# Attention's reciprocal as a logarithm, an exponential and a Newton step, with new orders on every engine

### What is the reference?

```python
def _aft_local(emb, wq, bq, wk, bk, wv, bv, wo, bo, pos_bias):
    q, k, v = emb @ wq + bq, emb @ wk + bk, emb @ wv + bv
    mask = (jnp.abs(idx[:, None] - idx[None, :]) < S)          # S = 64
    w = pos_bias * mask
    ek = jnp.exp(k - jnp.max(k, axis=1, keepdims=True))
    ew = jnp.exp(w - jnp.max(w, axis=1, keepdims=True))
    num = jnp.einsum('tj,bjd->btd', ew, ek * v)
    den = jnp.einsum('tj,bjd->btd', ew, ek)
    return (jax.nn.sigmoid(q) * num / den) @ wo + bo

def _L0_xattn_ref(x, pos_encod, ...):
    emb = x + pos_encod
    a = _layer_norm(_aft_local(emb, ...) + emb, gamma, beta)
    return _layer_norm(relu(a @ w1 + b1) @ w2 + b2 + a, gamma, beta)

def _L0_ffn_ref(x, w_gate, w_up, w_down):       # inputs to 8 bits, weights to -1, 0, 1
    return _bitlinear(silu(_bitlinear(x, w_gate)) * _bitlinear(x, w_up), w_down)

x = x + jnp.tanh(g_xattn[0]) * _L0_xattn_ref(_layernorm(x), ctx_1024, ...)
x = x + jnp.tanh(g_ffn[0]) * _L0_ffn_ref(_layernorm(x), w_gate, w_up, w_down)
```

### What does the change do?

The denominator's reciprocal is no longer one VectorE instruction. ScalarE writes the logarithm of the denominator to `et` and then exp(-logarithm) in place, which is an approximate reciprocal r. VectorE puts -r * den back in the denominator's bank (`defect`), GpSimd multiplies the gated numerator by r (`over_den`), and VectorE's last step multiplies it by (2 - r * den). The tables are loaded by hand, at 25 places. The lists of all engines and of the DMA queue are in a new order, and so is the assignment of PSUM banks; a few semaphores are merged.

```diff
+            def over_den(b, h):                                  # GpSimd
+                wait(pool, yn_ok, b, h + 1)
+                wait(pool, rden_ok, b, h + 1)
+                pool.tensor_tensor(th[:, h, :], th[:, h, :], et[:, h, :], ALU.mult).then_inc(yr_ok.sem, 1)
...
+            def log_den(b, h):                                   # ScalarE
+                wait(act, den_ps, b, h + 1)
+                wait(act, eT_ps, b, NT)
+                nc.scalar.activation(et[:, h, :], bank(b, "den", h), ACT.Ln).then_inc(lden_ok.sem, 1)
+            def exp_den(b, h):
+                wait(act, lden_ok, b, h + 1)
+                nc.scalar.activation(et[:, h, :], et[:, h, :], ACT.Exp, scale=-1.0).then_inc(rden_ok.sem, 1)
+            def tables(name):
+                nc.scalar.preload_act_table_set(name)
...
-            def inverse(b, h):                                   # VectorE
-                wait(dve, den_ps, b, h + 1)
-                nc.vector.reciprocal(bank(b, "den", h), bank(b, "den", h)).then_inc(rden_ok.sem, 1)
+            def defect(b, h):
+                wait(dve, rden_ok, b, h + 1)
+                nc.vector.scalar_tensor_tensor(bank(b, "den", h), et[:, h, :], -1.0, bank(b, "den", h),
+                                               ALU.mult, ALU.mult).then_inc(defect_ok.sem, 1)
...
             def divided(b, h):
-                wait(dve, yn_ok, b, h + 1)
-                wait(dve, rden_ok, b, h + 1)
-                nc.vector.tensor_tensor(bank(b, "den", h), bank(b, "den", h), th[:, h, :], ALU.mult).then_inc(y_ok.sem, 1)
+                wait(dve, yr_ok, b, h + 1)
+                wait(dve, defect_ok, b, h + 1)
+                nc.vector.scalar_tensor_tensor(bank(b, "den", h), bank(b, "den", h), 2.0, th[:, h, :],
+                                               ALU.add, ALU.mult).then_inc(y_ok.sem, 1)
```

The order of the DMA queue at the start, and TensorE's order where the first batch of the last two enters the quantised part:

```diff
             fetch_x(0, 0)
+            fetch_x(0, 1)
             fetch_ctx(0, 0)
-            fetch_x(0, 1)
+            fetch_ctx(0, 1)
+            fetch_wk()
             fetch_positions(0)
-            fetch_ctx(0, 1)
+            fetch_wqo()
             fetch_wv()
-            fetch_wk()
...
             xq_rows(6, 0)
+            hidden(7, 0, 1, HALF[1])
+            hidden(7, 1, 1, HALF[1])
+            gate(6, 0)
             feed_pair(7, 7, 0)
+            up(6, 0)
+            hidden(7, 2, 1, HALF[1])
+            gate(6, 1)
+            hidden(7, 3, 1, HALF[1])
+            up(6, 1)
...
             feed_pair(7, 0, 1)
+            hidden(7, 6, 1, HALF[1])
             feed_pair(7, 1, 1)
-            gate(6, 0)
...
+            hq_rows(6, 0)
             feed_pair(7, 4, 1)
             feed_pair(7, 5, 1)
             feed_pair(7, 6, 1)
             feed_pair(7, 7, 1)
-            gate(6, 1)
-            up(6, 1)
             xq_rows(6, 1)
```

More of the change, by code:

```diff
@@ L48 @@
 BANK = {
[L49 to L53, removed]
@@ L950, in exp_keys @@
                 wait(act, eT_ps, b, j + 1 - NT)
+                wait(act, y_ok, b, h - 1)
                 wait(act, sums_ok, b, 0)
@@ L1216, in _ @@
             emb_upper(3, 0)
+            emb_upper(3, 1)
+            token_quantise(0, 1)
+            xq_whole(0, 1)
+            bit_whole(2)
+            tables("silu_and_others")
+            silu(0, 0)
+            silu(0, 1)
+            normalise(1, 2, 0)
+            normalise(1, 2, 1)
+            half_sigmoid(3, 0)
+            product_scales(0, 1)
+            silu(0, 2)
+            hq_whole(0, 0)
+            half_sigmoid(3, 1)
             quantise(0, 1)
-            hq_whole(0, 0)
-            emb_upper(3, 1)
-            silu(0, 2)
             silu(0, 3)
+            normalise_tile(2, 0)
+            normalise_tile(2, 1)
+            normalise_tile(2, 2)
+            tables("natural_log_exp_and_others")
             exp_keys(3, 0, 0)
@@ L1258, in _ @@
+            silu(1, 0)
             hidden_upper(2, 3)
             hidden_whole(2, 3)
+            y_upper(3, 0)
+            y_upper(3, 1)
+            silu(1, 1)
+            normalise(1, 3, 1)
             hidden_upper(2, 4)
+            hidden_whole(2, 4)
+            normalise(4, 0, 0)
+            token_quantise(1, 1)
+            xq_whole(1, 1)
             hidden_upper(2, 5)
-            hidden_whole(2, 4)
+            hidden_upper(2, 6)
+            normalise(4, 0, 1)
             hidden_whole(2, 5)
-            normalise(4, 0, 0)
@@ L1265, in _ @@
-            y_upper(3, 1)
-            product_scales(1, 0)
-            silu(1, 0)
-            normalise(4, 0, 1)
-            normalise(1, 3, 1)
-            silu(1, 1)
+            hidden_whole(2, 6)
+            hq_whole(1, 0)
+            hidden_upper(2, 7)
+            hidden_whole(2, 7)
+            product_scales(1, 1)
+            silu(1, 2)
+            normalise_tile(3, 0)
+            normalise_tile(3, 1)
             emb_upper(4, 0)
             emb_upper(4, 1)
-            product_scales(1, 1)
@@ L1415, in _ @@
             exp_keys(6, 3, 1)
+            e_upper(6, 0)
+            e_upper(6, 1)
+            tables("silu_and_others")
+            silu(3, 2)
             half_sigmoid(6, 0)
             half_sigmoid(6, 1)
-            silu(3, 3)
-            e_upper(6, 0)
             tile_sums(6)
-            e_upper(6, 1)
             e_upper(6, 2)
             e_upper(6, 3)
-            hq_whole(3, 2)
+            hq_whole(3, 0)
+            quantise(3, 1)
+            silu(3, 3)
             normalise_tile(5, 0)
@@ L1504, in _ @@
             hidden_whole(6, 3)
-            normalise(5, 3, 0)
+            tables("natural_log_exp_and_others")
+            log_den(7, 0)
+            log_den(7, 1)
+            product_scales(5, 0)
+            exp_den(7, 0)
+            exp_den(7, 1)
+            tables("silu_and_others")
+            silu(5, 0)
+            silu(5, 1)
+            y_upper(7, 0)
+            y_upper(7, 1)
             hidden_upper(6, 4)
+            hidden_whole(6, 4)
+            normalise(5, 3, 1)
+            token_quantise(5, 1)
+            xq_whole(5, 1)
             hidden_upper(6, 5)
-            hidden_whole(6, 4)
             hidden_whole(6, 5)
-            token_quantise(5, 0)
-            y_upper(7, 1)
             hidden_upper(6, 6)
-            xq_whole(5, 0)
             hidden_whole(6, 6)
@@ L2046, in _ @@
             e_lower(2, 1)
-            hidden_lower(1, 1)
             e_lower(2, 2)
             e_lower(2, 3)
+            hidden_lower(1, 0)
+            hidden_lower(1, 1)
+            tile_stats(0, 3, 2)
+            hidden_lower(1, 2)
+            tile_stats(0, 3, 3)
+            mean_variance(0, 3, 1)
+            hidden_lower(1, 3)
+            hidden_lower(1, 4)
             token_max(0, 0)
-            bit_clip(1)
+            sum_lower(2)
+            gated(2, 0)
+            gated(2, 1)
@@ L2064, in _ @@
-            gated(2, 1)
             divided(2, 1)
-            hidden_lower(1, 4)
-            product(0, 0)
+            hidden_lower(1, 6)
+            hidden_lower(1, 7)
             y_lower(2, 0)
             y_lower(2, 1)
+            emb_lower(3, 0)
+            emb_lower(3, 1)
+            second_residual(1, 0)
+            second_residual(1, 1)
+            tile_stats(1, 2, 0)
+            tile_stats(1, 2, 1)
+            tile_stats(1, 2, 2)
+            tile_stats(1, 2, 3)
+            mean_variance(1, 2, 0)
@@ L2070, in _ @@
+            mean_variance(1, 2, 1)
+            first_residual(2, 0)
+            tile_stats(2, 1, 0)
+            product(0, 0)
             product_max(0, 0)
+            product(0, 1)
             scale_floor(0, 0)
-            hidden_lower(1, 5)
+            product_max(0, 1)
             scale_inverse(0, 0)
-            hidden_lower(1, 6)
-            product(0, 1)
-            hidden_lower(1, 7)
-            product_max(0, 1)
             scale_factor(0, 0)
+            tile_stats(2, 1, 1)
@@ L2105, in _ @@
-            scale_inverse(0, 2)
+            scale_factor(0, 2)
+            product(0, 3)
             weighted(3, 0, 0)
-            tile_stats(1, 2, 3)
+            weighted(3, 0, 1)
+            weighted(3, 1, 0)
+            scale_out(0, 1)
+            weighted(3, 1, 1)
             output(0, 0)
-            weighted(3, 0, 1)
-            tile_stats(2, 1, 1)
-            weighted(3, 1, 0)
-            weighted(3, 1, 1)
             weighted(3, 2, 0)
@@ L2150, in _ @@
+            defect(3, 0)
+            defect(3, 1)
             divided(3, 0)
+            divided(3, 1)
+            output(0, 2)
+            hidden_lower(2, 3)
             scale_out(0, 3)
-            token_scales(1, 0)
-            output(0, 2)
             output(0, 3)
-            inverse(3, 1)
-            hidden_lower(2, 3)
-            divided(3, 1)
+            product(1, 0)
+            product_max(1, 0)
+            y_lower(3, 0)
+            mean_variance(4, 0, 0)
             tile_stats(1, 3, 2)
-            y_lower(3, 0)
@@ L2180, in _ @@
-            tile_stats(5, 0, 0)
-            scale_inverse(1, 0)
```

(290 more changed lines are left out.)

1916 lines of the change are left out of this document (898 added, 1018 removed), and 20 rows, old and new, of the table BANK.

### Where does the old version spend its time?

One profiled execution on the slowest core, in us unless ns is written; L12 is line 12 of the kernel. 1 busy time (PEld: TensorE's weight loads), 2 busy tenths in 40 slices (PEclk: granted clock), 3 DMA queues, 4 the chain that ended last, 5 costly groups with the idle time before them and its releaser, 6 DMA issues. The chain is left out here.

```text
span 472.3 us, 10276 instructions
## 1 busy us (share of the span) xinstructions
PE 456.7 (97%) x3096; PEld 385.2 (82%) x3096; DVE 418.8 (89%) x1061; ACT 367.6 (78%) x700; POOL 267.4 (57%) x409
## 2 busy tenths in 40 slices
PE   8899999999999999999999999999999999999795
PEld 8688979888779887789878888788887889799453
DVE  7899997999899888978999889999898998977995
ACT  2755789998856887897669877787786868988974
POOL 7234693595127574373934875465945557469842
PEclk9999999999999999999999999999999999999999
DMA  6571260304440223202144430251511130332001
GB/s 208 147 249 44 92 223 22 68 3 78 101 111 12 59 62 112 53 23 57 34 112 70 68 119 6 46 99 26 124 23 36 26 111 12 52 76 67 0 24 67
DMA packets 64005, 34.48 MB, mean 73 GB/s; under 512 B 41937, under 2 KB 63441, under 8 KB 63953
## 3 DMA queue, kind: packets, MB, share of 16 engines
q1 hardware_dynamic: 62848, 33.83, 28.7%
q10 hardware_dynamic: 1104, 0.00, 0.1%
HBM read 20.20 MB, written 4.19 MB: 52 GB/s over the span
## 5 line engine op out<-in xcount | busy, mean ns | idle before, releaser
L2740 PE MATMUL ps<-w_hi,h_hi 128*128 128x256 f32 x256 | 73.7, 288 | 0.0
L2740 PE MATMUL ps<-w_lo,h_hi 128*128 128x256 f32 x256 | 71.3, 278 | 0.0
L2740 PE MATMUL ps<-w_hi,h_lo 128*128 128x256 f32 x256 | 71.2, 278 | 0.0
L996 ACT ACTIVATE h_hi<-ps,cols 128x512 fp32r<-128x512 f32 (+1 forms) x72 | 45.6, 641 | 16.8 <-PE ps L2740 14.4
L2740 PE MATMUL ps<-n1T_hi,w_hi 128*128 128x512 f32 (+1 forms) x144 | 55.9, 388 | 1.2 <-DVE n1T_lo L1775 0.7
L1746 DVE RECIPROCAL ps<-ps 128x512 f32<-128x512 f32 x16 | 53.5, 3352 | 0.0
L2740 PE MATMUL ps<-n1T_hi,w_lo 128*128 128x512 f32 (+1 forms) x144 | 52.9, 367 | 0.0
L2740 PE MATMUL ps<-n1T_lo,w_hi 128*128 128x512 f32 (+1 forms) x144 | 52.8, 367 | 0.0
L572 POOL TENSOR_TENSOR mv<-mv,cols 128x2 f32<-128x2 f32 x64 | 13.5, 211 | 67.7 <-DVE mv L1699 67.5
L1781 DVE TENSOR_TENSOR h_lo<-ps,h_hi 128x512 fp32r<-128x512 f32 (+1 forms) x72 | 43.2, 622 | 8.6 <-ACT ps L1001 8.5
L2740 PEld LDWEIGHTS ps<-w_hi,h_hi 128*128 128x128 f32 x256 | 48.2, 188 | 1.7 <-issue 0.2
(11 more groups left out here) (194 smaller groups left out, 1453.2 us busy)
## 6 DMA issues: line engine op xcount, KB each, us to landing
x_in<-in_x_dram SPq DMA_DIRECT2D x16, 256.0 KB, 3.0
emb<-in_ctx_dram SPq DMA_DIRECT2D x16, 256.0 KB, 3.2
work<-in_x_dram SPq DMA_DIRECT2D x8, 512.0 KB, 4.0
out_dram<-work SPq DMA_DIRECT2D x16, 256.0 KB, 2.3
work<-in_L_xattn_w_dram SPq DMA_DIRECT2D x2, 1024.0 KB, 7.6
work<-in_L_ffn_w_gate_dram SPq DMA_DIRECT2D x1, 1024.0 KB, 5.7
work<-in_L_ffn_w_up_dram SPq DMA_DIRECT2D x1, 1024.0 KB, 5.6
place_c<-in_L_ffn_w_down_dram SPq DMA_DIRECT2D x1, 1024.0 KB, 7.6
```

Of the source, the lines that this page charges most:

```text
L996: nc.scalar.activation(h_hi[:, m % RING, c], h_bank(b, m, p)[:, c], ACT.Relu, bias=b1_col[:, m:m + 1]).then_inc(h_hi_ok.sem, 1)
L2740: last = nc.tensor.matmul(dst, lhsT, rhs, start=(i == 0 and not begun), stop=(i == n - 1 and ends))
```

### How long did it take before?

| | before |
|---|---|
| median of three runs | 475.49 us |
| profiled execution, its own time | 474.36 us |
| its span | 472.3 us |
| instructions | 10276 |
| ScalarE table loads (three groups: 6, 5 and 1) | 12 |
| VectorE idle time on ScalarE's relu before `h_lo` | 8.5 us in 10 waits |
| GpSimd work in TensorE's path, longest wait | 1.2 us |
| granted TensorE clock | 1.00 in all but the last 13 us (0.97 there) |

### What was expected?

TensorE was taken to bound the kernel, busy for 456.7 of 472.3 us. Middle waits (under 3 us), head (perhaps 1 us) and tail (1 to 3 us) took 4 us off in sum: 475.5 to 471.5 us, range 466 to 478 us.

### What happened to the run time?

The kernel now needs 0.84% more time.

The kernel after takes 479.74 us (median of 20 runs, 477.68 to 481.17 us) and the kernel before 475.32 us (20 runs): a ratio of 1.0084, with a 95% interval of 1.0067 to 1.0100. That is slower by 4.4 us, where 471.5 us was forecast. The profiled execution took 481.10 us with a span of 479.4 us; that of before had 472.3 us. The profiled one is of the second group, and that of before had no such fall. The kernel before at full clock has a median of 474.4 to 474.6 us (two series with nine such executions each), so between executions at full clock the difference is about 3.4 us.

What follows compares the result with a forecast made beforehand.

Steps and rivals of the forecast that it cites:

- TensorE bounds the kernel: Whole span: TensorE is busy for 456.7 of 472.3 us, so gains elsewhere can act only through its 15.6 us idle time.
- VectorE's relief brings almost nothing: Whole span: VectorE falls from 418.8 to about 376 us, and this gain of 42 us becomes almost nothing on the path.
- The prices of the parts: Added work: defect and ScalarE passes 691 ns each, GpSimd multiplications 1289 ns, 13 more table loads at 1283 ns.
- the gain of 1 us at the start: Head of the kernel: x and the context now come before the weights, worth perhaps 1 us.
- the gain of 1 to 3 us at the end: Tail: batch 6's gate and up stand among the last hidden products, so silu and maximum finish while TensorE has work.
- The waits in the middle: Middle of the span: the few TensorE waits, under 3 us together, may go with more slack on VectorE.
- the 4 us: Whole kernel: the gain taken off in sum for middle waits, head and tail, from 475.5 to 471.5 us.
- ScalarE's load off as free: Whole span: ScalarE rises from 367.6 to about 406 us, 86% of the span, and does not pass TensorE.
- the risk: Between denominators and projection: ScalarE's two passes and table load stall each batch some 0.7 us; slower by over 0.5%: 0.15.
- The 481 us: Whole kernel: the time given by ScalarE's stall of some 0.7 us in each batch, with nothing won at the ends.

### Why was the prediction wrong?

The forecast was 471.5 us with a range to 478 us; the kernel took 479.74 us against 475.32 us before. The main cause of the slowdown is in two halves of about 2 us. One is the new order of the first 66 us, which makes TensorE wait: with five steps of it moved (the first value product on TensorE, the rounding of wq and its remainder, the two remainders of w1), the kernel took 477.25 us. The other is the work put on ScalarE: with its 32 logarithm and exponential passes and 10 of the 25 table loads left out, it took 477.24 us. With both done it took 475.26 us, the time of the kernel before (1.0 times, 0.996 to 1.004). The new banks, the DMA queue's new order, the merged semaphores and all other reordered steps stayed in that kernel, so in net they cost nothing beyond that interval. The size of each half is less sure than their sum: among executions at full clock the two are worth 1.2 and 1.4 us alone and 3.9 us together, among those in which the clock fell once 2.6, 1.6 and 4.9 us.

**That TensorE bounds the kernel and VectorE's relief brings almost nothing was right.** TensorE was busy for 456.7 of 472.3 us before. VectorE lost 37.5 us (418.8 to 381.3 us) and the time did not fall. The kernel with both causes taken away still has VectorE at 376.0 us, 43 us below the 418.8 us of before, and is not faster either.

**The prices of the parts were near.** The defect took 689 ns where 691 ns was taken, GpSimd's multiplication 1355 ns for 1289 ns, and the 25 table loads 1283 ns each. The logarithm (593 ns) and the exponential (629 ns) were cheaper than the 691 ns taken. That is 3 of the 7 us by which ScalarE's 399 us stay under the 406 us forecast; the rest is small differences in other passes. VectorE was forecast at 376 us and stood at 381.3 us. Of that, 1.7 us are the two remainders of w1, which took longer in their new place.

The Trainium skill, on its page "ScalarE: Activation LUTs", section "What ACT_TABLE_LOAD costs", gives 1283 ns for a load and a drain of about 1380 ns with every switch of sets. The trace agrees with the first and shows no drain. At 24 of the 25 loads, all but the one at the start, ScalarE's instruction before ends at most 0.03 us ahead of the load and the next one starts at most 0.04 us behind it, as here:

```profile
36.61 0.28 ACT L1013 ACTIVATE esum_hi<-ps 128x128 fp32r<-128x128 f32 x1
36.90 1.28 ACT L991 ACT_TABLE_LOAD   x1
38.22 0.60 ACT L983 ACTIVATE et<-ps 128x512 f32<-128x512 f32 x1
```

**The step that failed first was the gain of 1 us at the start.** The first product of the feed-forward part (the first hidden product), ahead of which TensorE has the same steps in both kernels, started at 65.62 us and not at 61.00 us; about 1.7 of these 4.6 us are a fall of the clock in that one execution. The gain was read from one pair of lines: x and the context before the weights. They do come earlier (TensorE's first transposes of data start at 13.44 us in place of 14.14 us). But the other lists were reordered too, and those were not read against the durations. Position transposes stood ahead of a value product, and TensorE waited 1.64 us for them (0.4 us with that product first). The two w1 remainders were moved to so late a place in VectorE's list that they ended at 65.52 us, while TensorE had nothing else to do from 63.54 us on. It waited 2.08 us for them; with them 14 us earlier, in an idle gap of VectorE, that wait was gone and the kernel took 477.83 us. They were also slow in the late place, 4.69 us for the pair while GpSimd ran two additions and a scaling, against 2.96 us in the kernel before and 2.47 us where GpSimd ran nothing. The first of the two instructions took 3277 ns while GpSimd's addition ran until 63.02 us, and 1276 ns alone. The two in the kernel after (shortest, median and longest in ns), and with them earlier:

```profile
L1718 DVE SCALAR_TENSOR_TENSOR w_lo<-work,cols,w_hi x2: 1492/2384/3277, 60.8 to 64.0; 128x1024 fp32r<-128x1024 f32 x2
L1718 DVE SCALAR_TENSOR_TENSOR w_lo<-work,cols,w_hi x2: 1275/1276/1276, 45.0 to 46.2; 128x1024 fp32r<-128x1024 f32 x2
```

The page "SBUF — State Buffer" of the Trainium skill, section "SBUF: two separate sides", says that VectorE with two SBUF inputs and a GpSimd instruction that reads SBUF take turns at one shared pair of ports, whole instructions at a time. The trace agrees, as this remainder reads w1 and its rounded part from SBUF.

**The second was the gain of 1 to 3 us at the end.** Gate and up of batch 6 do stand earlier, at 431 to 437 us. Yet TensorE's waits behind 430 us sum to 5.2 us after and 5.6 us before, and its idle time there to 8.9 and 8.8 us. The same short handovers to silu, rounding and transposes are left in the last 32 us, and none of them belongs to the steps that moved earlier.

**The waits in the middle did not go either.** They were counted with the other two in the 4 us. TensorE's idle time between 76 and 432 us is 2.0 us before and 1.9 us after. It is 0.9 us with the logarithm and exponential left out, so by this view VectorE's slack brought about 1 us there and the new passes took it back.

**The third was to write ScalarE's load off as free.** It was named as the risk, at 0.7 us in each batch. Measured by leaving the passes out it is 2.5 us in all by the medians (1.4 us at full clock), or 0.2 to 0.3 us in each of eight batches: real, but not large, and it comes although ScalarE is busy for only 83% of the span. About 1 us of it shows as idle time in the middle. The reading that the new passes, in a list worked in order, delay the relu and copies that TensorE needs, a little each time, fits this but is argued. The run took away the wait of GpSimd and VectorE for the approximate reciprocal as well, so the longer way from denominator to projection may be part of it. The 481 us that were named for this side lie near the 479.74 us by luck: about half of the loss comes from the start, which that sum had at nothing.

**The largest wait in the trace was a false trail.** VectorE waited 24.9 us for relu before it could form the remainder of the hidden layer, against 8.5 us before. With logarithm and exponential left out it still waited 23.7 us, in a kernel that was 2.5 us quicker. The waits before, after and with the passes left out:

```profile
DVE h_lo L1781 <- ACT ps L1001: 8.5, 10, 1.4
DVE h_lo L1878 <- ACT ps L1038: 24.9, 28, 3.3
DVE h_lo L1836 <- ACT ps L1038: 23.7, 26, 3.3
```

VectorE had become 37.5 us lighter, and so it came early to this step.

Not settled: how the loss divides between the two causes, which of ScalarE's passes, loads or the longer wait for them cost most, and what the DMA queue's new order does by itself; it was not tried alone.

### What carries over to other kernels?

When one engine is at 97% and the change rewrites every list, the sum is not the busy time of the relieved engine but the idle time of the bound one: go through what the bound engine waits for first, step by step from its start, and price each step that moved. A landmark that both kernels reach after the same work (here the first hidden product) splits a small loss into stretches, and leaving out the disputed work with the order kept says what it costs. Putting the old arithmetic into the new orders cost 42 us and the new arithmetic into the old ones 35 us, and both told nothing about a difference of 4 us.

### What did the runs show of the hardware?

TensorE's granted clock fell once to half its level (1.2 GHz in place of 2.4 GHz) in the profiled execution of after, at about 40 us. It was 0.50 from 41 to 43 us and 1.00 again from 44 us on. The stretches of 4 us around it, and one of 1 us in it:

```profile
36.00:40.00 4.00, 4.00 (x33) 3.59 (x32) 2.66 (x5) 3.88 (x7) 0.38 (x1) 1.00 0.73 246
40.00:44.00 4.00, 4.00 (x12) 3.13 (x11) 3.63 (x8) 3.98 (x6) 3.47 (x3) 0.57 0.03 8
44.00:48.00 4.00, 4.00 (x24) 3.46 (x23) 1.98 (x4) 2.47 (x4) 1.12 (x1) 1.00 0.00 0
...
41.00:42.00 1.00, 1.00 (x3) 0.73 (x3) 1.00 (x2) 1.00 (x2) 1.00 (x1) 0.50 0.00 0
```

TensorE was busy without a gap from 28 us to the fall; its idle time had come before, 1.6 us in 16 to 20 us and 1.2 us in 24 to 28 us. Such a fall is not the mark of the new kernel. In one series of 19 executions the kernel before had a clock of 0.998 or more in nine, with a median of 474.57 us, 0.995 or 0.996 in seven, with 476.2 us, and 0.988 or 0.989 in three, with 478.86 us. After, the two groups were 477.93 and 480.12 us, nine and eleven of 20. So one fall costs about 1.6 us in one kernel and 2.2 us in the other, and the difference between the kernels at full clock is still 3.4 us. The Trainium skill, "TensorE: Matmul & The Clock Gate", section "What's actually happening", says that the gate's rhythm does not restart with the kernel, so that one kernel can meet it differently from run to run; the two groups of one and the same kernel agree with that.
